# Attention's vector-bank work placed by a fixed table for one unit instead of by modelled cost

**Profiler page.** One profiled execution on the slowest core, in us unless ns is written; L12 is line 12 of the kernel. 1 busy time (PEld: TensorE's weight loads), 2 busy tenths in 40 slices (PEclk: granted clock), 3 DMA queues, 4 the chain that ended last, 5 costly groups with the idle time before them and its releaser, 6 DMA issues.

```text
span 922.2 us, 15179 instructions
## 1 busy us (share of the span) xinstructions
PE 793.0 (86%) x5440; PEld 465.6 (50%) x5440; DVE 675.4 (73%) x1020; ACT 553.3 (60%) x1063; POOL 374.5 (41%) x378
## 2 busy tenths in 40 slices
PE   5986889888988898889888988747999999999997
PEld 4543334333333333333333332645877877877875
DVE  5897588887877787778777860567777777777775
ACT  4931666676666666666766677544555555555553
POOL 6760122112211221122113224653766766667664
PEclk9985899999999999999999999957999999999998
DMA  6595411011101110111011000004232221221310
GB/s 210 177 297 171 150 38 26 13 38 39 36 3 38 38 36 4 38 38 37 3 38 38 1 2 2 1 1 120 58 68 60 77 68 52 80 70 48 80 35 11
DMA packets 33113, 53.98 MB, mean 59 GB/s; under 512 B 4768, under 2 KB 14496, under 8 KB 32544
## 3 DMA queue, kind: packets, MB, share of 16 engines
q1 hardware_dynamic: 31312, 50.48, 19.3%
q10 hardware_dynamic: 1744, 2.73, 0.8%
HBM read 37.34 MB, written 15.34 MB: 57 GB/s over the span
## 4 chain that ended last, share of the span: by engine, by line
PE 44%; POOL 20%; issue 13%; DVE 11%; ACT 10%; DMA 1%; POOLq 0%; DVEq 0%; ACTq 0%; SPq 0%
POOL gw_f L519 18%; PE ps L1044 15%; PE ps L1066 12%; PE ps L1008 9%; DVE neg L787 8%; ACT probs L607 6%; PE ps L1014 2%; PE ps L1029 2%; DMA x_sb<-in_x 1%; PE ps L971 1%; PE ps L972 1%; ACT k L573 1%; ACT xn L642 1%; ACT g_hi L683 1%; PE ps L965 1%
## 5 line engine op out<-in xcount | busy, mean ns | idle before, releaser
L787 DVE TENSOR_REDUCE neg<-ps 128x2 f32<-128x1024 f32 (+2 forms) x320 | 351.6, 1116 | 98.8 <-PE ps L1014 60.8
L607 ACT ACTIVATE probs<-ps 128x512 f32<-128x512 f32 (+2 forms) x640 | 320.5, 555 | 154.0 <-PE ps L1066 148.7
L453 POOL TENSOR_SCALAR_AFFINE_SELECT probs<-probs 128x512 f32<-128x512 f32 x128 | 81.6, 637 | 404.9 <-ACT probs L607 404.9
L519 POOL TENSOR_TENSOR gw_f<-g_f,wb 128x512 f32<-128x512 f32 x128 | 187.3, 1477 | 98.5 <-DVE g_f L898 98.4
L1066 PE MATMUL ps<-q,k 64*128 64x512 f32 (+3 forms) x768 | 150.5, 416 | 46.0 <-ACT probs L607 45.7
L1008 PE MATMUL ps<-k,q 64*128 64x512 f32 (+2 forms) x640 | 146.0, 453 | 28.9 <-DVE neg L787 28.1
L1044 PE MATMUL ps<-probs,v_unit 128*32 128x512 f32 (+3 forms) x1536 | 168.2, 511 | 0.4 <-POOL probs L453 0.2
L903 DVE TENSOR_TENSOR g_lo<-gw_f,g_hi 128x512 fp32r<-128x512 f32 x128 | 115.5, 903 | 53.8 <-ACT g_hi L683 53.6
L1066 PEld LDWEIGHTS ps<-q,k 64*128 64x128 f32 x768 | 68.8, 189 | 129.2 <-ACT probs L607 122.1
L683 ACT ACTIVATE g_hi<-gw_f 128x512 fp32r<-128x512 f32 x128 | 80.7, 632 | 73.9 <-POOL gw_f L519 67.0
L1008 PEld LDWEIGHTS ps<-k,q 64*128 64x128 f32 x640 | 63.1, 194 | 109.4 <-DVE neg L787 56.5
(11 more groups left out here) (115 smaller groups left out, 742.1 us busy)
## 6 DMA issues: line engine op xcount, KB each, us to landing
wb<-expert_w SPq DMA_DIRECT2D x64, 256.0 KB, 3.3
q<-q_split SPq DMA_DIRECT2D x64, 104.0 KB
k<-k_split SPq DMA_DIRECT2D x64, 96.0 KB
q_split<-qk_hi SPq DMA_DIRECT2D x16, 256.0 KB, 3.9
k_split<-qk_hi SPq DMA_DIRECT2D x16, 256.0 KB, 3.7
x_sb<-in_x SPq DMA_DIRECT2D x4, 512.0 KB, 4.3
q_split<-qk_lo SPq DMA_DIRECT2D x8, 256.0 KB, 4.0
k_split<-qk_lo SPq DMA_DIRECT2D x8, 256.0 KB, 3.8
```

The lines of the kernel that those rows point to most:

```text
L519: nc.gpsimd.tensor_tensor(gw_f[:, f % AHEAD, :], g_f[:, f % AHEAD, :], wb[:, f // 2, :], ALU.mult).then_inc(S["gw_done"], 1)
L607: nc.scalar.activation(probs[:, q % BUFS, heads[0]:heads[-1] + 1, off:], ps[:, at % SCORE_RING, 0:len(heads) * (CH - off)].rearrange("p (h ...
L787: nc.vector.tensor_reduce(dst, src, axis=X, op=ALU.max, negate=True).then_inc(S["emptied"], 1)
```

**Starting point.**

| | before |
|---|---|
| time, median of 3 runs (range) | 925.94 us (924.27 to 928.21) |
| profiled execution: its own time, its span | 924.12 us, 922.2 us |
| busy, whole span: PE, DVE, ACT, POOL | 793.0, 675.4, 553.3, 374.5 us |
| PE score matmuls L1066 / values L1044 / pieces L1008 / mask L1014 | 150.5 / 168.2 / 146.0 / 57.2 us |
| DVE maxima L787: busy, mean of one | 351.6 us (320), 1116 ns |
| ACT exponentials L607: busy, mean of one | 320.5 us (640), 555 ns |

**Computes.**

```python
h = _layernorm(x) * (1 + ca) + sa                  # x: 4 batches, 1024 tokens, 128 wide
q, k = apply_rope(h @ wq_w + wq_b), apply_rope(h @ wk_w + wk_b)   # 16 heads of 8
v = h @ wv_w + wv_b
scores = jnp.einsum('bnqh,bnkh->bnqk', q, k) / scale
scores = jnp.where(causal, scores, jnp.finfo(scores.dtype).min)
ctx = jnp.einsum('bnqk,bnkh->bnqh', jax.nn.softmax(scores, axis=-1), v)
x = x + ga * (ctx.transpose(0, 2, 1, 3).reshape(b, l, D) @ wo_w + wo_b)
# then a second layernorm and a mixture of 8 experts, top 2; the change leaves both alone
```

**Change tried.** Before, a piece's slot came from a running sum of modelled costs, in the order of their numbers; now a table `PERIOD` of (slot, kind, units ahead, which) is repeated for every unit. The order of the pieces within a unit changes, and the waits that went by the number of a piece (first use of a unit's loaded q and k, last piece of each chunk) go by its place instead. Values and the copying of contexts keep their places.

```diff
-VALUES_SLOT = 1
-CTX_AT = [CB * G + 2, SLOTS + 2]
+VALUES_SLOT = (1, 1, 1, 1, 1, 1, 1, 1, 1, 1, 1, 1)
+EVAC_ITEM = (2, 2)
...
+PERIOD = (
+    (0, PIECE, 1, 2), (2, PIECE, 1, 10), (2, PIECE, 1, 8), (8, PIECE, 1, 5), (10, CTX, -1, 1), (12, PIECE, 1, 17),
+    (14, PIECE, 1, 6), (15, NEG, 1, 0), (16, PIECE, 1, 11), (16, PIECE, 1, 13), (18, CTX, 0, 0), (19, PIECE, 2, 4),
+    (23, PIECE, 1, 18), (23, PIECE, 1, 9), (26, PIECE, 1, 12), (27, PIECE, 1, 14), (30, PIECE, 1, 19),
+    (31, PIECE, 1, 16), (36, PIECE, 1, 15), (38, PIECE, 2, 3), (42, PIECE, 2, 0), (42, NEG, 1, 1), (44, PIECE, 2, 7),
+    (46, PIECE, 2, 1),
+)
...
+    most = max(ahead for _, _, ahead, _ in PERIOD)
+    for u in range(-most, UNITS + 2):
+        for slot, kind, ahead, which in PERIOD:
+            if 0 <= u + ahead < UNITS:
+                place[kind, u + ahead, which] = len(place)
+                fills.setdefault(min(max(-1, SLOTS * u + slot), SLOTS * UNITS), []).append((kind, u + ahead, which))
...
-                dve.wait_ge(S["emptied"], PLACE[PIECE, v, NP - 1 if c else FIRST_CHUNK_PIECES - 1] + 1)
+                dve.wait_ge(S["emptied"], PLACE[PIECE, v, LAST_OF[v, c]] + 1)
...
-                if m == 0:
+                if (v, m) in FIRST_OF:
                     pe.wait_ge(qk_loaded[k], 16 * UNIT_DMAS * (v // BUFS + 1))
```

More of the change, by code:

```diff
@@ L102 @@
 NP = len(PIECES)
-NEG0_AT = FIRST_CHUNK_PIECES + 3
-NEG1_AT = 3
-EARLY = 3 * G
 PIECE, NEG, CTX = "piece", "neg", "ctx"
+PERIOD = (
[5 more added lines that the diff above has]
+)
@@ L109, in vector_banks @@
 def vector_banks():
-    step = [(CH - KEYS[(q + 2) % NQ][2]) * G for q in range(NQ)]
-    time = [(step[n // G] + 200 * (FIRST_ITEM[n // G + 1] - FIRST_ITEM[n // G])) / G for n in range(SLOTS)]
-    cost = [150 + 2 * w * len(banks[0]) for banks, _, _, w, _ in PIECES]
     fills, place = {}, {}
[L119 to L148, removed]
@@ L149, in vector_banks @@
-    fill(SLOTS * UNITS, CTX, UNITS - 1, 1)
-    assert i == len(begins) and len(place) == UNITS * (NP + 4)
+    most = max(ahead for _, _, ahead, _ in PERIOD)
[4 more added lines that the diff above has]
+                fills.setdefault(min(max(-1, SLOTS * u + slot), SLOTS * UNITS), []).append((kind, u + ahead, which))
+    assert len(place) == UNITS * (NP + 4)
@@ L151, in vector_banks, with in_turn @@
     return fills, place
 FILLS, PLACE = vector_banks()
+def in_turn(pieces, v):
+    return sorted(pieces, key=lambda m: PLACE[PIECE, v, m])
+CHUNK_PIECES = (range(FIRST_CHUNK_PIECES), range(FIRST_CHUNK_PIECES, NP))
+FIRST_OF = {(v, in_turn(range(NP), v)[0]) for v in range(UNITS)}
+LAST_OF = {(v, c): in_turn(CHUNK_PIECES[c], v)[-1] for v in range(UNITS) for c in range(2)}
 def build(nc, x, w_in5, cols_in, wo, wgT, w1T, w3T, w2T, cT, wmod,
@@ L619, in _ @@
                     exp(u, n)
-                    if n == FIRST_ITEM[1] + 2 and u:
+                    if n == FIRST_ITEM[1] + EVAC_ITEM[1] and u:
                         evacuate_context(u - 1, 1)
-                    if n == FIRST_ITEM[CB + 1] + 2:
+                    if n == FIRST_ITEM[CB + 1] + EVAC_ITEM[0]:
                         evacuate_context(u, 0)
@@ L826, in _ @@
                         reduce_piece(u, which)
-                        if which in (FIRST_CHUNK_PIECES - 1, NP - 1):
-                            split_neg(u, int(which == NP - 1))
+                        for c in range(2):
+                            if which == LAST_OF[u, c]:
+                                split_neg(u, c)
                     elif kind == NEG:
@@ L1090, in _ @@
                     if g >= 2:
-                        if j == VALUES_SLOT:
+                        if j == VALUES_SLOT[(g - 2) % NQ]:
                             weigh_values(*divmod(g - 2, NQ))
```

**Estimate beforehand.** The prediction took TensorE, in order and nearest to full, to bound attention, its idle time being what could be won: 925.9 - 22 (exponentials) - 5 (maxima) + 12 (new waits) = 911 us, between 899 and 922 us.

**Outcome.** Run time went down by 5.3%.

The kernel with the table takes **876.34 us** (875.45 to 877.11, 4 runs) against 925.11 us (923.78 to 928.21, 4 runs) on the same chip: ratio 0.9468, 95% interval 0.9441 to 0.9495, 48.8 us less. The profiled execution of after took 874.4 us by its span (922.2 us before).

What follows compares the result with a forecast made beforehand.

Steps and rivals of the forecast that it cites:

- What bounds attention: Steady attention: no engine full, in-order TensorE nearest at 87.6 us of 100; its idle time, 49 us together, can be won.
- Two fills at the end of a group cover the exponentials: Score pairs at a group's start: two fills ahead, mostly one before; two thirds of 33.5 us of waits go, 22 us.
- The maxima's transposition no longer stands between two pieces: The neg turn leaves its place between pieces, where TensorE waited 0.88 us; a third of 15.5 us goes, 5 us.
- 12 us taken back in new waits: Bunched pieces meet a VectorE that must be busier, and scores reach ScalarE later: some 12 us lost.
- The rival: Two more 0.88 us waits in about 15 units (26 us), only 17 us won: 935 us; slower by over 0.5%: 0.12.

**Why the prediction was wrong: its main mechanism held, its sizes and two of its steps did not.**

The cause of the 48.8 us: TensorE runs attention in program order and stood idle 67.7 of attention's 489.5 us, for ScalarE's exponentials and VectorE's maxima; the table places the same work so that it stood 22.8 us. Mostly it is the slots, the places between the pairs of scores into which the pieces (the matmuls for the row maxima) go; less is the order in which the pieces come. With the transpositions where the table has them, old slots and old order took 922.93 us, the table's slots alone 887.82, its order alone 906.82, both 876.34.

- **What bounds attention: right.** The forecast took TensorE's idle time as what could be won. Its busy time stayed (421.8 to 419.1 us in attention) and the idle time went.
- **Two fills at the end of a group cover the exponentials: right in kind, too small in size.** The forecast had 22 us for it; TensorE's waits for exponentials fell from 45.7 to 13.4 us, by 32.3 us, and its whole idle time ahead of scores, with short gaps that have no named cause, from 46.0 to 19.0 us, by 27.0 us. The forecast worked from the 33.5 us of a window that left out the first units, and let two thirds of them go; between 200 and 480 us nearly all went (22.5 to 3.5 us). The mechanism itself was shown both ways. When three pieces of the table moved from behind the second pair of scores to ahead of it, the kernel took 13.2 us more, and only the wait for exponentials rose; when three pieces of the old schedule moved the other way, it took 13.8 us less.
- **The maxima's transposition no longer stands between two pieces, worth 5 us: this step failed.** Before, the piece behind that transposition waited 0.88 us for VectorE in each of 15 units. With only the transpositions moved the kernel took 922.93 us against 924.52, and TensorE's waits for VectorE between 200 and 480 us were 12.7 us as before: the 0.88 us had become 0.51 us at the same piece and 0.38 us behind the transposition's new place. It was only where VectorE's backlog showed. What did remove the waits at pieces (20.6 us to none in attention, not 5 us) are slots and order together. Of the 12.7 us, 9.4 us of waits for VectorE were left with the new slots alone (6.3 us at pieces, 3.1 us at the maxima's transposition) and 6.6 us with the new order alone. With VectorE's reductions halved, which leaves out half of the maxima, the old order in the new slots had no such wait and ran a unit in 27.2 us instead of 28.3 (the table, with full reductions: 27.3): most of what the old order costs is waiting for VectorE. A smaller part is waiting for exponentials, 6.5 us between 200 and 480 us with the new slots alone against the table's 3.5. Why this order suits VectorE better is only argued: it puts short reductions (0.69 us against 1.22) of pieces 6 and 0 just ahead of the two transpositions of maxima.
- **12 us taken back in new waits: this step failed.** The only new wait with a name is that of the maxima's transposition for VectorE, 3.2 us in attention. The forecast feared that a busier VectorE and ScalarE would hold TensorE up. But both had been waiting for TensorE: before its reductions VectorE's idle time fell from 98.8 to 57.8 us, before its exponentials ScalarE's from 154.0 to 106.1 us. Feeding them more evenly used that idle time up, at 86.3 and 76.0 us of 100. The rival, in which bunches outrun the two pairs of banks (935 us), did not come about: in attention no piece waited for VectorE any more.
- **The sum.** 22 + 5 - 12 = 15 us were forecast. TensorE's idle time in attention fell by 27.0 us ahead of scores and by 21.2 us ahead of pieces, and rose by 3.2 us ahead of the maxima's transposition: 45.0 us net. The other 2.7 us by which attention is shorter are busy time. A slow clock after waits, which in three units of before cost about 4 us together (below), has its part in them; no term of the forecast held it.

**What to carry to other kernels.**

Where an in-order TensorE feeds two engines and none is full, add up its idle time over the whole stage from its busy time, and take that as the most that a better interleaving can win (here 44.9 of 67.7 us); idle time of the partners was room for it here, not a sign of new waits. Ask of each pair of dependent instructions how much independent work stands between them and whether that covers the partner's latency: moving three fillers by one slot was worth 13 to 14 us here. A wait at a conspicuous instruction may only be where a backlog shows: move that instruction alone before counting its wait as gain.

**What the runs showed of the hardware.**

TensorE's clock fell to its lower level within steady attention, after waits of less than a microsecond. In before, one unit has waits of 0.88, 0.33 and 0.45 us between 284.1 and 288.1 us, and then the granted clock of these two stretches (columns as above):

```profile
285.00:290.00 5.00, 3.96 (x28) 1.65 (x32) 3.48 (x5) 3.93 (x8) 0.00 (x0) 0.80 0.01 3
290.00:295.00 5.00, 4.97 (x40) 2.03 (x34) 2.96 (x5) 2.19 (x5) 0.00 (x0) 0.86 0.01 3
```

Eight value matmuls of one shape in before, 10 us apart, at the full clock and in that stretch:

```profile
279.11 1.07 PE L1044 MATMUL ps<-probs,v_unit 128*32 128x512 f32 x8
...
289.25 1.93 PE L1044 MATMUL ps<-probs,v_unit 128*32 128x512 f32 x8
```

At the lower level (1.2 instead of 2.4 GHz) they took 1.93 instead of 1.07 us. Three units of before lasted 31.7 to 31.8 us instead of 30.3, together about 4 us; most units with the same waits were spared. Between 200 and 500 us of after the granted clock is 1.00 throughout; later it dips once, to 0.83 between 505 and 515 us, after waits of 0.47, 0.22 and 0.57 us that follow the last piece. The Trainium skill (TensorE: Matmul & The Clock Gate, Part 1: The HAM clock gate) says that the clock is gated by how busy the array has lately been and runs at half rate in its idle state. This trace agrees on the rate, with 1.93 against 1.07 us.
